# Moving preparation steps, state copies and eight C products in a bidirectional Mamba kernel

## What was changed

- The sets `POOL_C` are chosen for each group: 30 products of a batch on GpSimd where there were 32. A pair of units of which only one is VectorE's takes a single product on VectorE and a C broadcast of its own; a batch has 20 broadcasts where it had 17.
- The second half of a convolution goes from PSUM into Silu without an Identity before it; the first half is still copied by Identity, and has a Silu of its own.
- States are kept by pairs of units: one copy in place of two.
- The convolution is issued in four parts at slots 7, 7, 8, 8; Silu is at slot 10 (9 before), `x_dbl` at 13 (15), the projections, the token steps, two closing steps and the slots of the exponentials move too, the latter by group.
- The ring of `dbx` counts only the units that GpSimd makes; `da_sb` has 4 slots (6 before). The load of `h_res` comes behind the loads of the next group.

```diff
-FIRST_STAGES = {"silu": 9, "x_dbl": 15}
+FIRST_STAGES = {"silu": 10, "x_dbl": 13}
...
-CONVOLVE = ((7, 8),) * NG
-CONVOLVE_READ = ((8, 9),) * NG
+CONVOLVE = (7, 7, 8, 8)
+CONVOLVE_READ = 8
...
-PROJECTIONS = {"z0": 5, "z1": 6, "z2": 4, "z3": 5, "h0": 4, "h1": 5}
-PROJECTIONS_READ = {"z0": 6, "z1": 7, "z2": 5, "z3": 6, "h0": 5, "h1": 6}
+PROJECTIONS = {"z0": 6, "z1": 6, "z2": 3, "z3": 6, "h0": 3, "h1": 4}
+PROJECTIONS_READ = {"z0": 6, "z1": 6, "z2": 5, "z3": 7, "h0": 4, "h1": 6}
...
-           "scale": 8, "keep": 9, "transpose": 13, "affine": 14, "largest": 15}
-EXPS_AFTER = (2, 4, 6, 8, 10, 16, 16, 16, 18, 24, 24, 24, 26, 28, 30, 32)
+           "scale": 8, "keep": 9, "transpose": 10, "affine": 13, "largest": 15}
+EXPS_AFTER = ((2, 4, 6, 8, 10, 14, 14, 16, 18, 24, 24, 24, 26, 28, 30, 32),
+              (2, 4, 6, 8, 10, 14, 14, 16, 18, 24, 24, 24, 26, 28, 30, 32),
+              (2, 4, 6, 8, 10, 14, 15, 16, 18, 20, 22, 25, 26, 28, 30, 32),
+              (2, 4, 6, 8, 10, 12, 14, 16, 18, 24, 24, 25, 26, 28, 30, 32))
...
-DA_SLOTS = 6
-TOKENS_TAKEN = (11, 0)
-TOKENS_SCALED = ((12, 13, 14, 15), (1, 2, 3, 4))
+DA_SLOTS = 4
+DBX_RING = 4
+TOKENS_TAKEN = (10, 0)
+TOKENS_SCALED = (((3, 2), (12, 13, 14, 15)), ((2, 3), (0, 1, 2, 3, 4)))
...
-POOL_C = ((0,1,4,5,8,9,12,13),) * (NG - 1) + ((0,1,4,5,8,9,12,14),)
+POOL_C = ((0, 1, 3, 8, 9, 12, 13),
+          (0, 2, 4, 5, 8, 9, 12, 13),
+          (0, 1, 4, 5, 9, 12, 13),
+          (0, 1, 4, 5, 8, 9, 12, 14))
...
             def times_b(b, s, n):
...
-                if not (group == 0 and n < RING):
-                    pool.wait_ge(scanned, 2 * (UNITS * group + n - RING + 1))
-                nc.gpsimd.tensor_tensor(dbx[:, n % RING], dtx_rep[:, r],
+                j = pool_b(b, s, n)
+                if j >= DBX_RING:
+                    pool.wait_ge(scanned, scan_of_pool_unit(j - DBX_RING) + 2)
+                nc.gpsimd.tensor_tensor(dbx[:, j % DBX_RING], dtx_rep[:, r],
...
                 if stage == "silu":
-                    act.wait_ge(conv_sb, DT * (q + 1))
-                    nc.scalar.activation(xs[:, par], xs[:, par], ACT.Silu).then_inc(xs_ready, 1)
+                    act.wait_ge(conv_ps, DT * (q + 1))
+                    bank = c_ps[:, 0, :] if zero else pre[:]
+                    nc.scalar.activation(xs[:, par, 1, :], bank, ACT.Silu, bias=conv_b[:, g, 1:2]).then_inc(conv_sb, 1)
+                    act.wait_ge(conv_sb, DT * q + 1)
+                    nc.scalar.activation(xs[:, par, 0, :], xs[:, par, 0, :], ACT.Silu).then_inc(xs_ready, 1)
...
             def keep_state(b, s, n):
-                act.wait_ge(scanned, DT * (UNITS * (NG * b + s) + n + 1))
-                nc.scalar.copy(carry[:, :, n:n + 1],
-                               hs[:, n % RING, :, last_column(s):last_column(s) + 1]).then_inc(carried, 1)
+                act.wait_ge(scanned, DT * (UNITS * (NG * b + s) + n + 2))
+                nc.scalar.copy(carry[:, :, n:n + 2].rearrange("p e u -> p u e"),
+                               hs[:, n % RING:n % RING + 2, :, last_column(s)]).then_inc(carried, 2)
...
-                        if n >= 2 and s in (0, 2):
-                            keep_state(b, s, n - 2)
-                        elif n < 2 and s in (1, 3):
-                            keep_state(b, s - 1, n - 2 + UNITS)
+                        if n % 2 and n >= 3 and s in (0, 2):
+                            keep_state(b, s, n - 3)
+                        elif n == 1 and s in (1, 3):
+                            keep_state(b, s - 1, UNITS - 2)
...
-                        for a in range(DT):
-                            if n == CONVOLVE[s][a] and not (last and s >= NG - 2):
-                                convolve(*following(*following(b, s)), a, before_conv[s])
+                        for k in range(TAPS):
+                            if n == CONVOLVE[k] and not (last and s >= NG - 2):
+                                convolve(*following(*following(b, s)), k // 2, before_conv[s], range(k % 2 * 2, k % 2 * 2 + 2))
```

More of the change, by code:

```diff
@@ L69, in place_of, with quad_of, by_token, token_half @@
     return n % (UNITS // DT) // 2
[L72 to L88, removed]
-def scan_of_token_half(j):
-    group, at = divmod(j, TOKEN_HALVES)
-    return 2 * UNITS * group + 2 * TOKEN_UNITS[at // 2] + at % 2
-def pool_b(b, s, n=0):
-    return (UNITS - len(TOKEN_UNITS)) * (NG * b + s) + sum(not by_token(m) for m in range(n))
+def quad_of(s, n):
+    return STATE_QUADS[s][half_of(n)][place_of(n)]
+def by_token(s, n):
+    return quad_of(s, n) in TOKEN_QUADS[s]
+TOKEN_UNITS = tuple(tuple(n for n in range(UNITS) if by_token(s, n)) for s in range(NG))
+TOKEN_HALVES = tuple((s, n, e) for s in range(NG) for n in TOKEN_UNITS[s] for e in range(2))
+POOL_UNITS = tuple((s, n) for s in range(NG) for n in range(UNITS) if not by_token(s, n))
+def token_half(b, s, n, e):
+    return len(TOKEN_HALVES) * b + TOKEN_HALVES.index((s, n, e))
+def scan_of_token_half(j):
+    b, at = divmod(j, len(TOKEN_HALVES))
+    s, n, e = TOKEN_HALVES[at]
+    return 2 * (UNITS * (NG * b + s) + n) + e
+def turned(b, s, k):
+    return token_half(b, s, max(n for n in TOKEN_UNITS[s] if quad_of(s, n) == k), 1) + 1
+def products(b, s, k, f=2):
+    with_quad = [i for i in range(NG) if k in TOKEN_QUADS[i]]
+    return 2 * QUAD * (2 * (len(with_quad) * b + sum(i < s for i in with_quad)) + (f if s in with_quad else 0))
+def last_with(b, s, k):
+    for i in range(s, s - NG - 1, -1):
+        if k in TOKEN_QUADS[i % NG]:
+            return (b, i) if i >= 0 else (b - 1, i + NG)
+def pool_b(b, s, n=0):
+    return len(POOL_UNITS) * b + sum((i, m) < (s, n) for i, m in POOL_UNITS)
[3 more added lines that the diff above has]
+    return 2 * (UNITS * (NG * b + s) + n)
 def slot_of(n):
@@ L266, in build @@
          rstd_last_ready, final_ready, stored, g_half, last_spread, last_rstd, x1_sum, final_dve,
-         dtx_t_ps, tokens_scaled, dbx_ps, xn_stored, xn_in) = [sem(n) for n in (
+         dtx_t_ps, dbx_ps, xn_stored, xn_in) = [sem(n) for n in (
              "w_in_in conv_in w_raw_in weights_in dt_cols_in cols_in ident_zero ident_ready pads_ready raw_zero half_ready small_dve select_ready weights_ps "
@@ L276, in build @@
              "rstd_last_ready final_ready stored g_half last_spread last_rstd x1_sum final_dve "
-             "dtx_t_ps tokens_scaled dbx_ps xn_stored xn_in").split()]
+             "dtx_t_ps dbx_ps xn_stored xn_in").split()]
         bc_in = [[sem(f"bc_in{half}_{k}") for k in range(B_QUADS)] for half in range(2)]
+        tokens_scaled = {k: sem(f"tokens_scaled{k}") for k in (3,)}
         b_cols_in = [sem(f"b_cols_in{half}") for half in range(2)]
@@ L419, in load_b_cols @@
                 if group >= 2:
-                    sp.wait_ge(tokens_scaled, TT * QUAD * (group - 1))
-                rows = bc_rows[s, QUAD * TOKEN_QUAD:QUAD * (TOKEN_QUAD + 1), 0, :]
+                    for k in TOKEN_QUADS[s]:
+                        sp.wait_ge(tokens_scaled[k], products(*last_with(*before(*before(b, s)), k), k))
+                first = min(TOKEN_QUADS[s])
+                rows = bc_rows[s, QUAD * first:, 0, :]
                 for t in range(TT):
-                    sp.dma_start(b_cols[:, s % 2, t, :], rows[:, t * P:(t + 1) * P].rearrange("i p -> p i"),
+                    sp.dma_start(b_cols[:, s % 2, t, QUAD * (first - 3):], rows[:, t * P:(t + 1) * P].rearrange("i p -> p i"),
                                  allow_slow_non_contiguous=True).then_inc(b_cols_in[s % 2], 16)
@@ L468, in batch @@
                         load_step(*nxt, 1)
+                    if s == 2:
+                        if b:
+                            sp.wait_ge(resid_ready, CHUNKS * b)
+                        sp.dma_start(h_res, tokens_of(b)).then_inc(h_res_ready, 16)
                     if last and s == NG - 1:
@@ L578, in batch @@
                         if n + B_AHEAD < UNITS:
-                            if not by_token(n + B_AHEAD):
+                            if not by_token(s, n + B_AHEAD):
                                 times_b(b, s, n + B_AHEAD)
@@ L686, in prepare, with scale_tokens @@
                     nc.scalar.preload_act_table_set(EXP)
-            def scale_tokens(b, s, f, at, slots):
+            def scale_tokens(b, s, f, n, order):
                 group = NG * b + s
[L691 to L699, removed]
+                quads, slots = order
+                work = [(k, t, i) for k in quads if k in TOKEN_QUADS[s] for t in range(2) for i in range(QUAD)]
+                at = slots.index(n)
+                for m in range(len(work) * at // len(slots), len(work) * (at + 1) // len(slots)):
+                    k, t, i = work[m]
+                    if m == 0:
+                        act.wait_ge(dtx_t_ps, 2 * group + f + 1)
+                        act.wait_ge(b_cols_in[s % 2], 16 * TT * (group // 2 + 1))
+                    if f == 0 and t == 0 and i == 0:
+                        before_it = last_with(*before(b, s), k)
```

(47 more changed lines are left out.)

48 lines of the change are left out of this document (21 added, 27 removed).

## The program it belongs to

```python
xz = jnp.einsum('bld,ed->ble', h, W_in)            # x: 256 channels, z: 256
x = silu(causal_conv(x, conv_w) + conv_b)          # 4 taps
dt, Bm, Cm = split(jnp.einsum('bld,ed->ble', x, Wx))
dt = softplus(dt @ Wdt.T + bdt)
dA = jnp.exp(dt[..., None] * A)                    # 16 states for each channel
dBx = (dt * x)[..., None] * Bm[:, :, None, :]
hc = dA_t * hc + dBx_t                             # the scan over tokens
y_t = jnp.einsum('bdn,bn->bd', hc, C_t)
y = (y + x * Dp) * silu(z)
out = y @ W_out.T
```

## Baseline

| | |
|---|---|
| median of three runs | 902.7 us (901.25 to 907.84) |
| the profiled execution's own time | 902.61 us |
| its span | 900.7 us |
| GpSimd (POOL) busy | 808.6 us, 90% |
| VectorE (DVE) busy | 790.4 us, 88% |
| ScalarE (ACT) busy | 698.7 us, 78% |
| TensorE matmul (PE) busy | 644.8 us, 72% |
| TensorE weight load (PEld) busy | 268.8 us, 30% |
| mean granted clock | 0.857 |

### One profiled run, no edit

One profiled execution on the slowest core, in us unless ns is written; L12 is line 12 of the kernel. 1 busy time (PEld: TensorE's weight loads), 2 busy tenths in 40 slices (PEclk: granted clock), 3 DMA queues, 4 the chain that ended last, 5 costly groups with the idle time before them and its releaser, 6 DMA issues. The chain is left out here.

```text
span 900.7 us, 9785 instructions
## 1 busy us (share of the span) xinstructions
PE 644.8 (72%) x2624; PEld 268.8 (30%) x2624; DVE 790.4 (88%) x807; ACT 698.7 (78%) x1214; POOL 808.6 (90%) x393
## 2 busy tenths in 40 slices
PE   7667786867777785958678685968569696557473
PEld 4323232313333231413233231423223132213223
DVE  2378999999898999999898999999898989999956
ACT  3587888886998888886997888887897888965514
POOL 0396999999999999999999999999999999999823
PEclk9769797979799797989899697989899798878787
DMA  3774647472675566473585556373584556484003
GB/s 64 184 172 93 147 90 144 103 156 72 122 185 104 117 139 136 96 158 80 118 189 101 113 128 134 102 156 97 106 178 85 129 111 132 112 163 164 24 1 94
DMA packets 79287, 108.11 MB, mean 120 GB/s; under 512 B 40832, under 2 KB 54144, under 8 KB 78976
## 3 DMA queue, kind: packets, MB, share of 16 engines
q1 hardware_dynamic: 79232, 107.48, 54.4%
HBM read 33.80 MB, written 6.55 MB: 45 GB/s over the span
## 5 line engine op out<-in xcount | busy, mean ns | idle before, releaser
L532 POOL TENSOR_TENSOR dbx<-step_rep,bc_rep 128x1024 f32<-128x1024 f32 x192 | 452.4, 2373 | 12.9 <-DMA step_rep<-step 10.8
L542 POOL TENSOR_TENSOR ch<-hs,bc_rep 128x1024 f32<-128x1024 f32 x128 | 303.1, 2368 | 21.5 <-PE y_ps L1295 19.4
L770 ACT ACTIVATE da_ps<-step_rep,neg_a 128x512 f32<-128x512 f32 x384 | 257.7, 697 | 79.1 <-DVE hs L1042 78.1
L1042 DVE TENSOR_TENSOR_SCAN hs<-da_ps,dbx 128x512 f32<-128x512 f32 x192 | 220.9, 1209 | 29.7 <-ACT da_ps L770 27.4
L1042 DVE TENSOR_TENSOR_SCAN hs<-da_ps,carry,dbx 128x512 f32<-128x512 f32 x192 | 232.9, 1268 | 15.5 <-ACT da_ps L770 12.8
L1295 PE MATMUL y_ps<-ch,stack 128*32 128x512 f32 x1024 | 158.0, 692 | 106.7 <-DVE ch L953 77.0
L698 ACT ACTIVATE dbx_tok<-c_ps,b_cols 128x256 f32<-128x256 f32 x256 | 152.9, 711 | 11.7 <-PE c_ps L1345 7.9
L953 DVE TENSOR_TENSOR ch<-hs,c_ps 128x2048 f32<-128x2048 f32 x60 | 135.9, 2266 | 0.0
L1243 PE MATMUL pre<-h_t,w_conv 128*128 128x512 f32 x248 | 117.1, 616 | 12.7 <-ACT xs L656 10.7
L1286 PE MATMUL c_ps<-x_dbl,select 128*128 128x512 f32 x136 | 98.2, 813 | 25.8 <-DVE ch L953 20.4
L1357 PE MATMUL da_ps<-ident,dbx_tok 128*128 128x128 f32 x512 | 75.6, 285 | 39.8 <-DVE hs L1042 39.6
(11 more groups left out here) (178 smaller groups left out, 621.6 us busy)
## 6 DMA issues: line engine op xcount, KB each, us to landing
step_rep<-step SPq DMA_DIRECT2D x128, 512.0 KB, 8.7
bc_rep<-bc_rows SPq DMA_DIRECT2D x48, 512.0 KB, 5.0
h_res<-in_L_attn_hidden_states SPq DMA_DIRECT2D x4, 512.0 KB, 8.1
x_rows<-xn SPq DMA_DIRECT2D x7, 256.0 KB, 7.8
h_in<-in_L_attn_hidden_states SPq DMA_DIRECT2D x3, 512.0 KB, 8.5
xn_rows<-xhat SPq DMA_DIRECT2D x6, 256.0 KB, 2.0
bc_rep<-x_rows SPq DMA_DIRECT2D x1, 1536.0 KB, 11.9
step_rep<-xn_rows SPq DMA_DIRECT2D x1, 1536.0 KB, 6.5
```

The lines of the kernel that those rows point to most:

```text
L532: nc.gpsimd.tensor_tensor(dbx[:, n % RING], dtx_rep[:, r], b_rep[:, s % 2, k, :].unsqueeze(1).to_broadcast([P, 2, CHUNK]), ALU.mult).then_ ...
L542: nc.gpsimd.tensor_tensor(ch[:, n % RING], hs[:, n % RING], c_rep[:, s % 2, k, :].unsqueeze(1).to_broadcast([P, 2, CHUNK]), ALU.mult).then ...
L770: nc.scalar.activation(bank, dt_rep[:, r, e, :], ACT.Exp, scale=neg_a[:, half_of(unit), 2 * (unit % 2) + e, g, k:k + 1]).then_inc(da_ready, 1)
L1042: nc.vector.tensor_tensor_scan(in_scan_order(hs[:, n % RING, e, :], s), in_scan_order(factor, s), in_scan_order(term, s), initial, ALU.mul ...
```

## Timing with the edit

The kernel now needs 1.6% less time.

| | before | after |
|---|---|---|
| median | 903.25 us (4 runs, 901.25 to 907.84) | 889.6 us (4 runs, 884.76 to 892.16) |
| the profiled execution: own time, span | 902.61, 900.7 us | 891.39, 889.6 us |
| busy POOL / DVE / ACT | 808.6 / 790.4 / 698.7 us | 790.6 / 797.9 / 689.5 us |

The ratio is 0.9837, 95% interval 0.9807 to 0.9867: the kernel became some 14 us faster (13.7 us by the medians).

The account below looks back on a forecast made before the run. GpSimd was taken to set the pace, VectorE close behind. VectorE's 188.6 us busy plus 9 us idle gave 197.6 us a batch, 2.4 us less, about 10 us over four batches: 893 us, range 881 to 905 us.

Parts of the forecast that it names:

- GpSimd has the least slack, VectorE comes next: Unit loop: in two 200 us stretches GpSimd is busy 196.6 and 195.5 us, VectorE 186.4 and 186.1 us; GpSimd sets the pace.
- the floor of 884 us: Whole kernel: GpSimd's limit on the gain, its load being 19 us less after the change.
- Cost of the moved products: Unit loop: eight C products leave GpSimd at 2.37 us each (19.0 us); VectorE takes them at 1.20 us each (9.6 us).
- The way to a slower end: Unit loop: VectorE keeps all its waits, added products stand in full, 903 + 9.6, about 912 us; slower by over 1%: 0.14.
- VectorE's idle time falls by a third: Unit loop: VectorE's idle time per batch of four groups falls from about 13.7 to 9 us.
- ScalarE's shorter work: ScalarE in the loop: half the state copies, about 11 us less; Identity gone against Silu cut in two, some 6 us less.
- Earlier convolutions: Preparation steps in the loop: earlier convolutions remove part of the 24.6 us in which ScalarE waits for them.
- Head and tail stay: Before and after the unit loop: the kernel's head and tail, about 105 us, should stay.

## Afterwards

### Why the prediction was right

The forecast was 893 us with 881 to 905; the measured median is 889.6 us, ratio 0.9837 (0.9807 to 0.9867). The main cause is two halves of the change that pay only together. Before, GpSimd was full (392.1 of 400 us busy in the middle of the loop) with VectorE close behind. Eight C products left GpSimd (19 us of its work) and VectorE took them; the new slots, the new form of Silu and the shorter state copies are the other half. VectorE's busy time rose by 7.5 us, but its waits fell by 17.7 us, from 54.4 to 36.7 us. With the products moved alone the kernel took 899.71 us, 3.2 us less than before (ratio 0.9953), and VectorE's waits were 43.7 us; with all the rest but the old product sets it took 902.52 us, no less than before (0.9998), and the waits were 55.4 us. Why the rest needs the new sets is open.

- **GpSimd has the least slack, VectorE comes next: right.** With half of GpSimd's C products left out the kernel before took 888.45 us, 15 us less, although GpSimd's busy time fell by 127 us; beyond 15 us VectorE stands in the way. With eight more products moved the changed kernel took 898.29 us, 8 us longer: VectorE then had 16.4 us of 400 idle and GpSimd 22.2 us. The range's lower end, 881 us, lies below the floor of 884 us that the forecast itself gives for GpSimd.
- **Cost of the moved products, 2.37 us off GpSimd and 1.20 us onto VectorE each: right** (2369 and 1199 ns). The way to a slower end, that VectorE keeps all its waits and the time becomes 912 us, did not come: with the products alone, and ScalarE's old steps, the time was 899.71 us.
- **VectorE's idle time falls by a third, from 13.7 to 9 us a batch: right in size.** Its waits in the loop fell by 17.7 of 54.4 us, just a third, where the forecast had about 19 us; in the middle of the loop the idle time fell from 13.7 to 7.9 us in 200 us. The third was not worked out from the rows, so that it fits is in part luck. The 3 us between forecast and median are no more than the spread of the runs (884.76 to 892.16 us).
- **That ScalarE's shorter work would do this: not shown, and the waits speak against it.** The prediction read VectorE's waits from one form of the scan, 12.8 of 15.5 us for exponentials; over all forms it was 34.2 of 54.4 us. Moving the products alone, with ScalarE's work unchanged, took these waits to 21.6 us; with ScalarE's work shortened as well they were 26.0 us. What the rest of the change took away is idle time without a releaser in the profile (16.4 to 7.9 us). The saved work itself is as estimated (state copies 22.4 to 12.0 us; Identity and Silu 19.1 + 14.8 to 9.6 + 9.6 + 8.7 us, 6.0 us less), but work alone is cheap: 5.5 us of useless copies cost 1 to 3 us, the 64 copies put back some 3 us, neither clear of the spread.
- **No term for what covers a wait, and none for the slots.** Identity with one wide Silu put back cost 8 to 9 us (897.71 us). It adds 6.0 us of work, and the table load then no longer covers the wait for TensorE (6.9 us of waiting where there was 0.2). That the cover is the larger part is argued from the cheap useless copies; no run changes it alone. The old slots of preparation, projections, closing and tokens cost 8 to 10 us (897.78 us).
- **Earlier convolutions: wrong.** Slots 7, 7, 8, 8 for four half-convolutions are the same slots as 7 and 8 for two whole ones. ScalarE's wait for them fell from 24.6 to 18.7 us (18.5 + 0.2) because the second half is now read behind a table load, not because it is made earlier: with Identity ahead of the load again, and all slots new, the wait was 24.6 us as before (17.7 + 6.9).
- **Head and tail stay: right.** The span lost 11.1 us and the last scan came 10.9 us earlier.

What stays open: why the other parts do not pay with the old product sets. A full GpSimd is not the reason: with half of GpSimd's products left out as well, the other parts cost 4 to 5 us (892.52 against 888.45 us; ratios 0.9875 and 0.9820). ScalarE waits longer for TensorE's projections there (16.0 us of 400 against 5.5 us), as if the slots were fitted to the new sets, but VectorE's waits are the same in sum (22.9 and 22.6 us), and no run separates the slots in that kernel. The new sets also change which units GpSimd takes, not only how many; the two were not separated. The shares of the single parts do not add up either: put back one at a time, Silu, slots and copies cost 8, 6 to 10 and 3 us, more than the 10 us that they give together over the products alone.

The granted clock is higher after (0.882 against 0.857 in the profiled runs). It is not shown as a cause. Over 46 runs of the kernel before, with clocks of 0.851 to 0.863, time and clock are almost unrelated (correlation -0.12); in the four runs of the changed kernel the longer ones have the lower clock (892.16 us at 0.882, 884.76 us at 0.891), so a part in the spread is not excluded. But the changed kernel with the old sets, at 0.869 to 0.880, was no faster than before, with the old slots, at 0.876 to 0.885, it took 897.78 us, and the two kernels with halved products were faster than before with profiled runs at 0.843 and 0.841.

### What to carry to other kernels

Where two engines are both nearly full, move work by what both have left: taking from the fuller one gains only until the other, with the waits it keeps, becomes the limit, so cut those waits in the same change and measure each half without the other. A step's slot and what its wait is covered by can count for more than its length: here an Identity put back ahead of a table load cost 8 us, while a like amount of useless work on the same engine cost 1 to 3 us. Test that a shorter engine pays by adding the same time back as useless work before giving it a term in the sum. And when a wait falls, look at which half of the change it fell with: here more than half of the fall came with the moved products, and not with the shorter engine that the wait was put down to.

### What the runs showed of the hardware that was not expected

- The 1.28 us table load in front of an activation runs while that activation's input is still being made: the load began at 377.83 us, TensorE's matmuls for the input ended at 379.17 us (modelled), and Silu began at 379.21 us with no wait on record, whereas with an Identity in its place, ahead of the load, ScalarE waited 1.39 us first.
- With half of GpSimd's C products left out, the granted clock of TensorE was 0.843 and 0.841 where the kernels with whole products had 0.857 and 0.871, with the same number of matmuls (2624). Why is not known from these runs.
